# A Mamba layer and a gated linear-attention layer in one kernel: the last residual added inside TensorE's accumulation, with loads and stores of the second layer interleaved

## The chip, the cores and the metric

The kernel runs on one core of one Trainium2 chip. A core has TensorE (PE in the profile, PEld for its weight loads), VectorE (DVE), ScalarE (ACT), GpSimd (POOL) and SyncE (SP, which here only issues DMAs; SPq is its queue). Each engine takes its instructions in order and waits on semaphores. The metric is the device time of one execution in microseconds. The kernel before took 1042.97 us as the median of 3 runs (1042.48 to 1046.67).

## The reference

The input is x of shape (4, 1024, 256): four batches, 1024 steps, 256 channels. Two layers follow, each with a residual.

```python
x = x + _L0_attn_ref(_layernorm(x, axis=-1), ...)     # selective scan over the 1024 steps
x = x + _L0_ffn_ref(_layernorm(x, axis=-1), ...)      # gated linear attention

# the second layer, whose attention runs over the four batches of one step:
x = jax.nn.silu(x_prev * conv_w[:, 0] + x * conv_w[:, 1])
q = jax.nn.silu(x @ Wq); k = x @ Wk; v = x @ Wv; g = x @ Wg
...                                                    # rotary, routing to one of two slots
qk = jnp.einsum('bhld,bhmd->bhlm', q_exp, k_exp) * HDK ** (-0.5)
o = jnp.einsum('bhlm,bhmd->bhld', qk * mask, v)
o = (o - mu) / jnp.sqrt(var + EPS)
out = jax.nn.silu(g) * o.reshape(b, l, d)
return out @ Wout
```

The change touches only the very last step, `x + (... @ Wout)`, and the transfers around it.

## The kernel before

The program has three stages: a preparation of the scan's operands, the selective scan (some 650 us in the middle of the span), and the second layer, called phase F here, which begins about 850 us after the span's start and is the only part that changes.

Phase F goes over the 1024 steps in LT = 8 tiles of 128 steps. A tile holds the 128 steps on the partitions and four batches of 256 channels in the free dimension, so most of its tensors are 128x1024 in float32. Every engine has its own hand-written loop over a step number i, and works on several tiles at once in each step: tile i is the "main" one, tile i+1 is prepared, tile i-2 is finished. The order inside each loop is the program order of that engine, and nothing else reorders it. The functions the change and the prediction speak of are these.

- `phase_f_sync` (SP, L298): issues the loads of tile lt (`f_load`, L293: `y` and `base`, 512 KB each, into one of two input buffers) and the stores of the outputs. A load of tile lt waits until `f_x1` has reached lt - 1, that is until the input buffer is free.
- `x1(lt)` (POOL, L366): adds the two loaded tensors to x after the first layer, `fy[lt % 6]`. Statistics and normalisation of the second layer start from it, and it is also the residual of the end.
- POOL's loop (L400): in step i it does `rstds(i+2)`, `x1(i+3)`, `gates(i-1)` (L378, multiplies the gate of tile i-1), `values(i)` (L384, three adds of the attention sums), `residual(i-2)` (L394).
- PE's loop (L524): `gate_transposes(i-2)`, `keys_23(i)`, `transposes(i+1)`, `gates_01(i)`, `gates_23(i)`, `output(i-2)` (L515, eight matmuls with Wout into PSUM banks 6 and 7), then the projections of tile i+1.
- ACT's loop (L621): `normalise(i+1)`, `gT_copies(i-2)` (copies the transposed gated values out of PSUM for `output`), `routing(i)`, and later `evacuate(i-2)` (L615), which copies banks 6 and 7 to `fout`; `squares(i)` (L606) stands last.
- DVE's loop (L822) ends each step with `av_product(i, 0..3)` and `gated(i-1)` (L809), which waits for `gates(i-1)` on POOL. The next `gate_transposes` on PE waits for `gated`.
- Before, the residual of tiles 0 to 6 is added by POOL to the copied result (`residual`), and that of tile 7 by DVE straight from PSUM (`last_residual`, L815). The store of a tile waits for that add.

Of the kernel before, what the change touches and what calls it, by code (L numbers as in the profile page):

```python
# [21 lines left out]
ALU = mybir.AluOpType  # L22
# [3 lines left out]
B, L, D, N, R = 4, 1024, 256, 32, 64  # L26
P = 128
EPS = 1e-5
LT = L // P
# [19 lines left out]
BANK = 512  # L49
# [23 lines left out]
def build(nc, x, W_bc, W_dt, b_dt, A_log, D_param, conv_w, Wq, Wk, Wv, Wg, router_w, Wout, out):  # L73
    ctx = ExitStack()
    with ctx:
# [38 lines left out]
        ident = sb("ident", [P, P])  # L114
# [6 lines left out]
        def bank(i, n=1):  # L121
            return psum[:, i * BANK:(i + n) * BANK]
# [10 lines left out]
            f_x1 f_stats f_aggr f_veps f_rstd f_shift  # L133
            f_xn f_xnT f_tap f_conv f_xcT f_proj_v f_proj_q f_proj_k0 f_proj_k1 f_proj_k23 f_proj_g f_q f_g f_df f_th
            f_qk_prod f_qkd f_ind f_eq f_cnt f_rcp f_sm f_wt f_cf f_av f_av_sum f_sq f_sumsq f_wt2 f_gvar f_seed
            f_square f_slope f_newton f_root f_factor f_gscaled f_gated f_gT_psum f_gT f_outp f_evac f_out f_last_out""".split()
        S = {n: sem(n) for n in names}
        x_loaded = [sem(f"x_loaded{k}") for k in range(2)]
        b_stored = [sem(f"b_stored{k}") for k in range(2)]
# [7 lines left out]
        out_stored = [sem(f"out_stored{k}") for k in range(2)]  # L147
# [37 lines left out]
        FY = 6  # L185
# [112 lines left out]
        def phase_f_sync(eng):  # L298
            def load(lt):
                eng.wait_ge(S["f_x1"], lt - 1)  # L300
                f_load(eng, lt, lt % 2)

            load(2)
            m_done(eng)
            for lt in range(3, LT):
                load(lt)
            for lt in range(LT):
                if lt < LT - 1:
                    eng.wait_ge(S["f_out"], lt + 1)
                else:  # L310
                    eng.wait_ge(S["f_last_out"], 1)
                eng.dma_start(dram(out, lt * (P * D), (D, P), (L * D, B), (1, D)),
                              fout[lt % 2].rearrange("p (b d) -> p b d", b=B)).then_inc(out_stored[lt % 2], 16)
            for k in range(2):
                eng.wait_ge(out_stored[k], 16 * (LT // 2))
# [48 lines left out]
        def phase_f_pool(pool):  # L364

            def x1(lt):  # L366
                pool.wait_ge(f_loaded[lt % 2], 32 * (lt // 2 + 1))
                if lt >= FY:
                    pool.wait_ge(S["f_out"], lt - FY + 1)
                pool.tensor_tensor(fy[lt % FY], fraw[lt % 2], fbase[lt % 2], ALU.add).then_inc(S["f_x1"], 1)  # L370

            def rstds(lt):
# [18 lines left out]
                    pool.tensor_tensor(o[:, 0:n], o[:, 0:n], arena[:, AV_TMP[m]:AV_TMP[m] + n], ALU.add)\  # L391
                        .then_inc(S["f_av_sum"], 1)

            def residual(lt):  # L394
                pool.wait_ge(S["f_evac"], lt + 1)
                pool.tensor_tensor(fout[lt % 2], fout[lt % 2], fy[lt % FY], ALU.add).then_inc(S["f_out"], 1)

            x1(0)
            x1(1)
            for i in range(-2, LT + 1):  # L400
                if i + 2 < LT:
                    rstds(i + 2)
                if 2 <= i + 3 < LT:
                    x1(i + 3)
                if 0 <= i - 1 < LT:
                    gates(i - 1)
                if 0 <= i < LT:
                    values(i)
                if 0 <= i - 2:
                    residual(i - 2)  # L410

        def routing_columns(pe):

# [20 lines left out]
        def phase_f_pe(pe):  # L434
# [67 lines left out]
            def gate_transposes(lt):  # L502
                pe.wait_ge(S["f_gated"], lt + 1)
                if lt:
                    pe.wait_ge(S["f_evac"], lt)
                else:
                    pe.wait_ge(S["y_evac"], CHUNKS)
                for h in range(2):
                    for p in range(B):
                        o = 6 * BANK + (h * B + B - 1 - p) * P  # L510
                        tr = nc.tensor.transpose(psum[:, o:o + P], fgt[:, p * D + h * P:p * D + (h + 1) * P],
                                                 ident[:, :])
                    tr.then_inc(S["f_gT_psum"], 1)

            def output(lt):  # L515
                pe.wait_ge(S["f_gT"], 2 * lt + 2)
                for b in range(B):
                    for h in range(2):
                        mm = nc.tensor.matmul(psum[:, 6 * BANK + b * D:6 * BANK + (b + 1) * D],  # L519
                                              fgT[:, (h * B + b) * P:(h * B + b + 1) * P],  # L520
                                              w_out[:, h * D:(h + 1) * D], start=(h == 0), stop=(h == 1))
                mm.then_inc(S["f_outp"], 1)

            for i in range(-1, LT + 2):  # L524
# [25 lines left out]
        def phase_f_act(act):  # L550
# [64 lines left out]
            def evacuate(lt):  # L615
                act.wait_ge(S["f_outp"], lt + 1)
                if lt >= 2:
                    act.wait_ge(out_stored[lt % 2], 16 * (lt // 2))
                nc.scalar.copy(fout[lt % 2], bank(6, 2)).then_inc(S["f_evac"], 1)

            for i in range(-1, LT + 2):  # L621
                main, ahead, done = 0 <= i < LT, i + 1 < LT, 0 <= i - 2
# [10 lines left out]
                    gate_silu(i, 1)  # L633
                if ahead:
                    conv_silu(i + 1)
                if done and i - 2 < LT - 1:
                    evacuate(i - 2)
                if ahead:
                    query_silu(i + 1)
# [3 lines left out]
        def phase_f_dve(dve):  # L643
# [168 lines left out]
                    dve.wait_ge(S["f_gT_psum"], 2 * lt)  # L812
                V.tensor_tensor(fgt, fo[lt % 2], fg[lt % 2], ALU.mult).then_inc(S["f_gated"], 1)

            def last_residual():  # L815
                lt = LT - 1
                dve.wait_ge(S["f_outp"], lt + 1)
                dve.wait_ge(out_stored[lt % 2], 16 * (lt // 2))
                V.tensor_tensor(fout[lt % 2], fy[lt % FY], bank(6, 2), ALU.add).then_inc(S["f_last_out"], 1)

            dve.wait_ge(S["tables_ready"], B + 1)
            for i in range(-2, LT + 1):  # L822
                main, last = 0 <= i < LT, 0 <= i - 1
# [71 lines left out]
                        av_product(i, m)  # L895
                if last:
                    gated(i - 1)
            last_residual()

        block = ctx.enter_context(nc.Block())  # L900

# [721 lines left out]
```

## Time and profile before

| what | value |
|---|---|
| median of 3 runs | 1042.97 us |
| the profiled execution's own time | 1042.48 us |
| its span in the trace | 1040.5 us |
| PE busy | 900.3 us (87%) |
| DVE busy | 881.7 us (85%) |
| ACT busy | 456.5 us (44%) |
| POOL busy | 399.9 us (38%) |

The span is the stretch from the first to the last recorded event; the execution's own time is 2.0 us more. Busy shares are means over three stages with different limits, so phase F has to be read by itself. A timeline row gives start, duration, engine, line, operation, the tensors written and read, the shapes and a count of merged instructions; in square brackets stands how long the engine was idle before it and what ended the wait. A float32 matmul is shown as two instructions, so the eight matmuls of `output` are 16 in the trace.

### The profile page before, as it was taken

To read this page: it belongs to the slowest core of one execution; us is meant where nothing else is said; L and a number is where in the kernel's file an instruction comes from. 1 tells how busy PE (TensorE), PEld (TensorE's weight loads), DVE (VectorE), ACT (ScalarE), POOL (GpSimd) and SP (SyncE) were. 2 spreads that over 40 slices of the span, in tenths; PEclk is the share of its full clock that TensorE was granted. 3 is DMA by queue.
4 is the path that set the end of the run, shared out by engine and by line. 5 is a ranking of instruction groups with operands and counts; after the bars stand their busy time and mean duration, and the time that the engine had idled before them with its cause. 6 is when DMAs were issued, how large, how long until landed. Compare 5 with 4: busy or idle time off the path is not lost.

```text
span 1040.5 us, 22824 instructions
## 1 busy us (share of the span) xinstructions
PE 900.3 (87%) x7440; PEld 582.1 (56%) x7440; DVE 881.7 (85%) x1117; ACT 456.5 (44%) x798; POOL 399.9 (38%) x705
## 2 busy tenths in 40 slices
PE   5566453539999999999999999999999988999994
PEld 3334232425656566565665656656566536787883
DVE  6565676049999999999999999999999984899884
ACT  1554554514444444444444444444444414454541
POOL 6343551313333333333333333333333452546534
PEclk9775755569999999999999999999999998999997
DMA  9399999591211211211211211211211315110001
GB/s 324 74 151 161 195 175 130 89 173 52 70 54 50 68 52 51 66 53 53 64 54 53 62 56 52 62 56 54 60 57 53 107 55 163 41 61 21 29 33 60
DMA packets 206072, 85.74 MB, mean 82 GB/s; under 512 B 139220, under 2 KB 196052, under 8 KB 205268
## 3 DMA queue, kind: packets, MB, share of 16 engines
q1 hardware_dynamic: 206036, 85.30, 35.8%
q8 instruction: 18, 0.29, 0.1%
q14 instruction: 18, 0.15, 0.0%
HBM read 45.85 MB, written 39.42 MB: 82 GB/s over the span
## 4 chain that ended last, share of the span: by engine, by line
PE 66%; SPq 16%; DVE 8%; issue 3%; POOL 3%; ACT 2%; DMA 1%; ACTq 0%; DVEq 0%; POOLq 0%
PE psum L1291 24%; PE psum L1322 22%; PE psum L1278 10%; PE psum L450 6%; SPq L966 6%; SPq L1019 5%; DVE arena L1594 3%; POOL arena L391 2%; PE psum L519 2%; SPq L983 1%; SPq L960 1%; POOL arena L382 1%; DVE delta_mov L698 1%; ACT arena L556 1%; DMA delta_terms<-arena 1%
## 5 line engine op out<-in xcount | busy, mean ns | idle before, releaser
L1594 DVE TENSOR_TENSOR_SCAN arena<-arena,psum 128x1024 f32<-128x1024 f32 x256 | 585.4, 2287 | 8.8
L1415 ACT ACTIVATE arena<-psum 128x512 f32<-128x512 f32 x512 | 281.1, 603 | 350.3 <-PE psum L1278 307.3
L1322 PEld LDWEIGHTS psum<-du_mov,b_sta 96*128 96x128 bf16 x2048 | 199.7, 130 | 239.0 <-issue 213.9
L1322 PE MATMUL psum<-du_mov,b_sta 96*128 96x128 bf16 x2048 | 271.2, 313 | 20.3 <-DVE arena L1594 20.3
L1291 PE MATMUL psum<-arena,c_sta 128*32 128x256 f32 x2048 | 280.4, 629 | 3.0 <-DVE arena L1594 3.0
L1172 POOL TENSOR_TENSOR carry<-arena 128x64 f32<-128x64 f32 x252 | 118.8, 471 | 394.2 <-DVE arena L1594 385.7
L1278 PE MATMUL psum<-delta_mov,a_sta 96*128 96x128 bf16 x2048 | 171.7, 228 | 12.0 <-DMA delta_mov<-delta_terms 9.2
L1278 PEld LDWEIGHTS psum<-delta_mov,a_sta 96*128 96x128 bf16 x2048 | 151.8, 110 | 15.2 <-issue 9.5
L450 PE MATMUL psum<-delta_mov,arena 128*128 128x256 f32 (+6 forms) x544 | 117.1, 374 | 7.1 <-ACT arena L571 7.1
L450 PEld LDWEIGHTS psum<-delta_mov,arena 128*128 128x128 f32 x544 | 90.8, 199 | 29.1 <-ACT arena L571 8.9
L1591 DVE TENSOR_TENSOR psum<-psum,carry 128x64 f32<-128x64 f32 x256 | 54.9, 214 | 40.0 <-DMA delta_terms<-arena 40.0
L1175 POOL TENSOR_TENSOR arena<-zeros 128x64 f32<-128x64 f32 x256 | 77.6, 303 | 20.1
L1234 PE MATMUL psum<-arena 128*64 128x512 f32 x32 | 29.3, 1071 | 51.0 <-ACT arena L1363 51.0
L1291 PEld LDWEIGHTS psum<-arena,c_sta 128*32 128x32 f32 x2048 | 40.9, 108 | 32.2 <-DVE arena L1594 3.9
L1128 POOL TENSOR_TENSOR arena<-c_sta,arena 128x1024 f32<-128x1024 f32 x8 | 18.8, 2348 | 63.5 <-ACT arena L1402 63.5
L1234 PEld LDWEIGHTS psum<-arena 128*64 128x64 f32 x32 | 6.0, 217 | 63.8 <-ACT arena L1363 53.9
L391 POOL TENSOR_TENSOR arena<-arena 128x768 f32<-128x768 f32 (+2 forms) x24 | 36.0, 1501 | 8.9 <-DVE arena L747 6.6
L382 POOL TENSOR_TENSOR arena<-arena,delta_mov 128x1024 f32<-128x1024 f32 x8 | 15.5, 1933 | 60.5 <-DVE delta_mov L806 60.5
L1472 DVE BATCH_NORM_STATS2 arena<-arena 128x6 f32<-128x256 f32 x32 | 11.2, 411 | 28.1 <-DMA arena<-in_L_attn_x 28.0
L693 DVE TENSOR_TENSOR arena<-arena,psum 128x512 f32<-128x512 f32 (+3 forms) x32 | 14.3, 481 | 23.5 <-ACT delta_mov L587 12.0
L519 PE MATMUL psum<-delta_mov,arena 128*128 128x256 f32 x128 | 31.3, 401 | 2.8 <-ACT arena L613 2.8
L1210 PE MATMUL psum<-ident,arena 128*128 128x128 f32 x64 | 15.6, 391 | 17.6 <-DVE arena L1541 12.0
(142 smaller groups left out, 762.9 us busy)
## 6 DMA issues: line engine op xcount, KB each, us to landing
du_terms<-arena SPq DMA_DIRECT2D x48, 256.0 KB, 3.8
du_mov<-du_terms SPq DMA_DIRECT2D x128, 96.0 KB
b_terms<-delta_mov SPq DMA_DIRECT2D x6, 1024.0 KB, 11.0
delta_terms<-arena SPq DMA_DIRECT2D x48, 128.0 KB, 5.2
delta_mov<-delta_terms SPq DMA_DIRECT2D x128, 48.0 KB
b_sta<-b_terms SPq DMA_DIRECT2D x64, 96.0 KB
arena<-in_L_attn_x SPq DMA_DIRECT2D x8, 512.0 KB, 5.4
base<-arena SPq DMA_DIRECT2D x8, 512.0 KB, 4.5
```

The costliest lines, as they stand in the source:

```text
L391: pool.tensor_tensor(o[:, 0:n], o[:, 0:n], arena[:, AV_TMP[m]:AV_TMP[m] + n], ALU.add)\
L450: mm = nc.tensor.matmul(psum[:, at:at + n], xc, w_all[:, h * WCOLS + col:h * WCOLS + col + n], start=(h == 0), stop=(h == 1))
L519: mm = nc.tensor.matmul(psum[:, 6 * BANK + b * D:6 * BANK + (b + 1) * D], fgT[:, (h * B + b) * P:(h * B + b + 1) * P], w_out[:, h * D:(h + ...
L966: sp_.dma_start(dram(scratch_d, s * per_term + offset, *dims_), part(which)).then_inc(count, 16)
L1172: ins = pool.tensor_tensor(carry[:, g, :], seg[:, :, 0], before[:, :, TS - 1], ALU.mult)
L1175: pool.tensor_tensor(seg[:, :, 0], zeros[:, :], zeros[:, :], ALU.add)\
L1278: mm = nc.tensor.matmul(psum[:, (4 + u % 2) * BANK + i * P:(4 + u % 2) * BANK + (i + 1) * P], a_sta[0:ROWS, dg * P:(dg + 1) * P], sub(delt ...
L1291: mm = nc.tensor.matmul(psum[32 * j:32 * j + 32, (6 + k) * BANK:(6 + k) * BANK + D], c_sta[k][:, t * 32:(t + 1) * 32], sub(arena, 0, P, (2 ...
L1322: mm = nc.tensor.matmul(sub(psum, 0, P, o, (4, 4), (TS, GD // 2)), b_sta[k][0:ROWS, (s * 4 + tg) * P:(s * 4 + tg + 1) * P], sub(du_mov[k], ...
L1415: nc.scalar.activation(sub(arena, 0, P, k * CHUNK_ELEMS + u * 16 * TS, (TS, 16), (D * TS, SUBS), (1, TS)), sub(psum, 0, P, (4 + u % 2) * B ...
L1591: nc.vector.tensor_tensor(firsts, firsts, carry[:, g, :], ALU.add)\
L1594: nc.vector.tensor_tensor_scan(state[s][:, seg], decay[k][:, (s * D + g * GD) * TS:(s * D + (g + 1) * GD) * TS], psum[:, 2 * (step % 2) * ...
```

## The change

Five edits, all in phase F.

1. `output(lt)` on PE first issues two matmuls of the identity with `fy` (128x512 each, one per PSUM bank), and the eight matmuls with Wout accumulate on top. The residual is so part of the result in PSUM.
2. POOL's `residual` and DVE's `last_residual` are gone. `x1(6)` and `x1(7)` wait for `f_outp` where they waited for `f_out`.
3. `evacuate` on ACT is two copies of 128x512 in place of one of 128x1024, and is done for tile 7 too.
4. The store of a tile waits for the second of these copies (`f_evac` at 2 lt + 2).
5. On SP the loads of tiles 4 to 7 are no longer all ahead of the first store: the order is load 4, store 0, load 5, store 1, load 6, store 2, load 7, store 3, and then the stores 4 to 7.

```diff
             load(2)
             m_done(eng)
-            for lt in range(3, LT):
-                load(lt)
+            load(3)
             for lt in range(LT):
-                if lt < LT - 1:
-                    eng.wait_ge(S["f_out"], lt + 1)
-                else:
-                    eng.wait_ge(S["f_last_out"], 1)
+                if lt + 4 < LT:
+                    load(lt + 4)
+                eng.wait_ge(S["f_evac"], 2 * lt + 2)
                 eng.dma_start(dram(out, lt * (P * D), (D, P), (L * D, B), (1, D)),
                               fout[lt % 2].rearrange("p (b d) -> p b d", b=B)).then_inc(out_stored[lt % 2], 16)
...
                 if lt >= FY:
-                    pool.wait_ge(S["f_out"], lt - FY + 1)
+                    pool.wait_ge(S["f_outp"], lt - FY + 1)
...
-            def residual(lt):
-                pool.wait_ge(S["f_evac"], lt + 1)
-                pool.tensor_tensor(fout[lt % 2], fout[lt % 2], fy[lt % FY], ALU.add).then_inc(S["f_out"], 1)
...
-                if 0 <= i - 2:
-                    residual(i - 2)
...
                 if lt:
-                    pe.wait_ge(S["f_evac"], lt)
+                    pe.wait_ge(S["f_evac"], 2 * lt)
...
             def output(lt):
                 pe.wait_ge(S["f_gT"], 2 * lt + 2)
+                for half in range(2):
+                    nc.tensor.matmul(bank(6 + half), ident[:, :], fy[lt % FY][:, half * BANK:(half + 1) * BANK],
+                                     start=True, stop=False, skip_group_check=True)
                 for b in range(B):
                     for h in range(2):
                         mm = nc.tensor.matmul(psum[:, 6 * BANK + b * D:6 * BANK + (b + 1) * D],
                                               fgT[:, (h * B + b) * P:(h * B + b + 1) * P],
-                                              w_out[:, h * D:(h + 1) * D], start=(h == 0), stop=(h == 1))
+                                              w_out[:, h * D:(h + 1) * D], start=False, stop=(h == 1),
+                                              skip_group_check=True)
                 mm.then_inc(S["f_outp"], 1)
...
-                nc.scalar.copy(fout[lt % 2], bank(6, 2)).then_inc(S["f_evac"], 1)
+                for half in range(2):
+                    nc.scalar.copy(fout[lt % 2][:, half * BANK:(half + 1) * BANK], bank(6 + half))\
+                        .then_inc(S["f_evac"], 1)
...
-                if done and i - 2 < LT - 1:
+                if done:
                     evacuate(i - 2)
...
-            def last_residual():
-                lt = LT - 1
-                dve.wait_ge(S["f_outp"], lt + 1)
-                dve.wait_ge(out_stored[lt % 2], 16 * (lt // 2))
-                V.tensor_tensor(fout[lt % 2], fy[lt % FY], bank(6, 2), ALU.add).then_inc(S["f_last_out"], 1)
```

The order on three engines shows where things now stand. In these rows `du_mov0` is the memory that holds the two input buffers, `out_0` is the output, and the lines of the changed kernel are some 9 lower from L400 on.

SP, the end of its program in the kernel before: the loads of tiles 6 and 7, then all eight stores.

```order
L295 DMA du_mov0<-y 128x4x256 [waits f_x1]
L295 DMA du_mov0<-base 128x4x256
L295 DMA du_mov0<-y 128x4x256 [waits f_x1]
L295 DMA du_mov0<-base 128x4x256
L312 DMA out_0<-arena 128x4x256 [waits f_out] x7
L312 DMA out_0<-arena 128x4x256 [waits f_last_out]
```

The same loads in the changed kernel, where L310 are the stores (of tile 1, tile 2, and then tiles 3 to 7).

```order
L310 DMA out_0<-arena 128x4x256 [waits f_evac]
L295 DMA du_mov0<-y 128x4x256 [waits f_x1]
L295 DMA du_mov0<-base 128x4x256
L310 DMA out_0<-arena 128x4x256 [waits f_evac]
L295 DMA du_mov0<-y 128x4x256 [waits f_x1]
L295 DMA du_mov0<-base 128x4x256
L310 DMA out_0<-arena 128x4x256 [waits f_evac] x5
```

Each of the loads 5, 6 and 7 now stands behind a store that waits for ACT's copies of tile 0, 1 and 2.

POOL, from the last add of `values(2)` to the first of `values(3)`, before: L391 `values`, L396 `residual`, L376 `rstds`, L370 `x1(6)`, L382 `gates(2)`.

```order
L391 TENSOR_TENSOR arena<-arena 128x256 [waits f_av_sum,f_av]
L396 TENSOR_TENSOR arena<-arena 128x1024 [waits f_evac]
L376 TENSOR_TENSOR delta_mov1<-delta_mov1,delta_mov0 128x4 [waits f_xn,f_veps]
L370 TENSOR_TENSOR arena<-du_mov0 128x1024 [waits f_out,f_loaded0]
L382 TENSOR_TENSOR arena<-arena,delta_mov1 128x1024 [waits f_g,f_factor]
L391 TENSOR_TENSOR arena<-arena 128x768 [waits f_av]
```

And now, with the lines L389, L374, L368 and L380 for the same four functions:

```order
L389 TENSOR_TENSOR arena<-arena 128x256 [waits f_av_sum,f_av]
L374 TENSOR_TENSOR delta_mov1<-delta_mov1,delta_mov0 128x4 [waits f_xn,f_veps]
L368 TENSOR_TENSOR arena<-du_mov0 128x1024 [waits f_outp,f_loaded0]
L380 TENSOR_TENSOR arena<-arena,delta_mov1 128x1024 [waits f_g,f_factor]
L389 TENSOR_TENSOR arena<-arena 128x768 [waits f_av]
```

The add of the residual is gone, and `x1`, which waits for a load (`f_loaded0`), still stands ahead of `gates`.

PE, around `output` in one step, before (L519 is `output`, L450 the projections):

```order
L450 MATMUL psum<-delta_mov0,arena 128x256 x3
L519 MATMUL psum<-delta_mov0,arena 128x256 [waits f_gT]
L519 MATMUL psum<-delta_mov0,arena 128x256 x7
L450 MATMUL psum<-delta_mov0,arena 128x128 [waits f_g,f_xcT]
L450 MATMUL psum<-delta_mov0,arena 128x128 x7
```

And now, where L510 are the two matmuls of the identity and L514 the eight with Wout:

```order
L442 MATMUL psum<-delta_mov0,arena 128x256 x3
L510 MATMUL psum<-arena,ident 128x512 [waits f_gT]
L510 MATMUL psum<-arena,ident 128x512
L514 MATMUL psum<-delta_mov0,arena 128x256 x8
L442 MATMUL psum<-delta_mov0,arena 128x128 [waits f_g,f_xcT]
L442 MATMUL psum<-delta_mov0,arena 128x128 x7
```

Two matmuls of 512 columns are new behind the wait for `f_gT`, in each of eight steps.

## Rows read from the trace of the kernel before

**Rows 1.** Windows: us, busy time and count of each engine, PE clock, DMA share, GB/s.
```profile
908.40:927.20 18.80, 18.80 (x102) 15.77 (x100) 16.10 (x49) 9.06 (x18) 10.39 (x7) 1.00 0.18 57
927.20:946.10 18.90, 18.90 (x102) 15.68 (x101) 17.99 (x45) 8.74 (x18) 11.25 (x8) 1.00 0.08 28
946.10:966.00 19.90, 19.62 (x102) 15.66 (x101) 18.86 (x51) 9.75 (x19) 12.26 (x8) 1.00 0.08 28
```

**Rows 2.** Timeline of POOL in step i = 2: start us, us, instruction, idle before.
```profile
907.69 1.02 POOL L376 TENSOR_TENSOR delta_mov<-delta_mov 128x4 f32<-128x4 f32 x1 [1.24 <-DVE delta_mov L671]
908.68 2.36 POOL L370 TENSOR_TENSOR arena<-du_mov 128x1024 f32<-128x1024 f32 x1
919.17 1.93 POOL L382 TENSOR_TENSOR arena<-arena,delta_mov 128x1024 f32<-128x1024 f32 x1 [8.12 <-DVE delta_mov L806]
921.06 4.90 POOL L391 TENSOR_TENSOR arena<-arena 128x768 f32<-128x768 f32 x3
925.91 2.37 POOL L396 TENSOR_TENSOR arena<-arena 128x1024 f32<-128x1024 f32 x1
```

**Rows 3.** Timeline of SP's queue: the two DMAs of load 5.
```profile
876.06 0.37 SPq L295 DMA_DIRECT2D du_mov<-y  x1
876.47 0.60 SPq L295 DMA_DIRECT2D du_mov<-base  x1
```

**Rows 4.** Timeline of PE around the outputs of tiles 0 and 1.
```profile
915.08 3.62 PE L519 MATMUL psum<-delta_mov,arena 128*128 128x256 f32 x16
918.54 8.91 PE L450 MATMUL psum<-delta_mov,arena 128*128 128x128 f32 x44
927.28 1.04 PE L511 MATMUL psum<-ident,arena 128*128 128x128 f32 x8
933.89 3.62 PE L519 MATMUL psum<-delta_mov,arena 128*128 128x256 f32 x16
```

**Rows 5.** Matmuls by form: line, shapes, xcount, busy us, mean ns, idle before.
```profile
L450 PE MATMUL psum<-delta_mov,arena 128*128 128x512 f32 x32 | 15.8, 618 | 0.0
```

**Rows 6.** Timeline of ACT and DVE between tile 0's copy and tile 1's output.
```profile
918.74 1.01 ACT L619 COPY arena<-psum 128x1024 f32<-128x1024 f32 x1 [1.27 <-PE psum L519]
921.13 2.81 DVE L813 TENSOR_TENSOR arena<-arena 128x1024 f32<-128x1024 f32 x1 [0.26 <-POOL arena L382]
925.99 1.06 ACT L606 ACTIVATE arena<-arena 128x1024 f32<-128x1024 f32 x1 [4.87 <-POOL arena L391]
926.95 2.06 ACT L556 ACTIVATE arena<-arena,delta_mov 128x256 f32<-128x256 f32 x4
928.92 1.04 ACT L613 COPY arena<-psum 128x512 f32<-128x512 f32 x2
930.44 3.62 PE L450 MATMUL psum<-delta_mov,arena 128*128 128x256 f32 x16
```

**Rows 7.** DMA issues of phase F (KB, median us to landing); landing of all L295.
```profile
du_mov<-base SPq DMA_DIRECT2D x6, 512.0 KB, 5.2
DMA to landing us min/median/max: 3.6/4.8/7.3
```

**Rows 8.** Windows: one microsecond while load 5 lands, columns as in rows 1.
```profile
879.00:880.00 1.00, 0.37 (x2) 0.00 (x0) 1.00 (x3) 0.59 (x2) 0.00 (x0) 1.00 1.08 384
```

**Rows 9.** L671 of DVE: duration min/median/max in ns.
```profile
L671 DVE TENSOR_SCALAR delta_mov<-delta_mov x8: 170/171/1534, 852.4 to 966.4; 128x4 f32<-128x4 f32 x8
```

**Rows 10.** Timeline: tile 3's copy, and the end of the span.
```profile
977.00 1.01 ACT L619 COPY arena<-psum 128x1024 f32<-128x1024 f32 x1 [0.91 <-PE psum L519]
...
1019.18 1.97 PE L511 MATMUL psum<-ident,arena 128*128 128x128 f32 x8 [5.29 <-DVE arena L813]
...
1023.22 5.91 PE L519 MATMUL psum<-delta_mov,arena 128*128 128x256 f32 x16 [2.07 <-ACT arena L613]
...
1035.88 1.22 DVE L819 TENSOR_TENSOR arena<-arena,psum 128x1024 f32<-128x1024 f32 x1 [5.79 <-PE psum L519]
```

**Rows 11.** Windows late in phase F: the clock after PE's idle time, columns as in rows 1.
```profile
1018.00:1019.00 1.00, 0.00 (x0) 0.00 (x0) 1.00 (x1) 0.00 (x0) 0.86 (x2) 0.50 0.00 0
```

More of the change, by code:

```diff
@@ L135, in build @@
             f_qk_prod f_qkd f_ind f_eq f_cnt f_rcp f_sm f_wt f_cf f_av f_av_sum f_sq f_sumsq f_wt2 f_gvar f_seed
-            f_square f_slope f_newton f_root f_factor f_gscaled f_gated f_gT_psum f_gT f_outp f_evac f_out f_last_out""".split()
+            f_square f_slope f_newton f_root f_factor f_gscaled f_gated f_gT_psum f_gT f_outp f_evac""".split()
         S = {n: sem(n) for n in names}
@@ L897, in phase_f_dve @@
                     gated(i - 1)
-            last_residual()
         block = ctx.enter_context(nc.Block())
```

## Prediction

> **What bounds the kernel now.** Only phase F changes, so I cut it by windows first, one per step. The reader is to see in [rows 1] that PE is busy in every microsecond of steps i = 2 and 3 (18.80 of 18.80, 18.90 of 18.90) at full clock, and in 19.62 of 19.90 in step 4, where DVE is close behind with 18.86. So PE sets the pace, one step costs 18.8 to 18.9 us, and step 4, with 1.0 us more, is DVE's. POOL is busy for 10 to 12 us of a step. Then I read POOL's timeline, because the change removes work there and leaves a wait for a load: in step 2 it does `rstds(4)` at 907.69, `x1(5)` at 908.68 without any wait, and `gates(1)` at 919.17 [rows 2]. Next SP's queue: the base half of load 5, which `x1(5)` needs, is issued at 876.47 [rows 3] and so has 32 us to land. Last the chain from `gates(1)` to the next output: `gated(1)` on DVE 921.13, the sums on POOL until 925.96, `squares` 925.99, `normalise` 926.95, `gT_copies` 928.92, the gate projections of PE 930.44, `output(1)` 933.89 [rows 2, 4, 6].
>
> **Edit 1, the identity matmuls: slower, 1.73 us each step on PE.** The eight matmuls of `output(0)` run from 915.08 until the next group starts at 918.54 [rows 4], 3.46 us for 8 x 256 = 2048 columns. Two matmuls of 512 columns in the same type are 1024 columns: 1.73 us. From below, eight transposes of 128 columns take 1.04 us [rows 4]; from above, four instructions at the 618 ns of a 128x512 one [rows 5] are 2.47 us. I take 1.73, because the row is the same operation in the same place. They stand behind the wait for `f_gT`, so no idle time of PE before that wait hides them, except where PE waits afterwards anyway: after `output(5)` PE is idle for 5.29 us [rows 10], which hides all of that one.
>
> **Edit 2, POOL's and DVE's adds go.** POOL's add takes 2.37 us a tile [rows 2], and nothing waits for it but the store and the `rstds` behind it. What it costs DVE shows in [rows 9]: the 128x4 operation L671 takes 171 ns as a rule and 1534 ns at most, which is when it lies under POOL's add. By program order the statistics of tiles 5, 6 and 7 (steps 3 to 5) are those that run beside an add. That is 1.36 us of DVE in three steps, and it counts only where DVE is the bound, as in step 4: there the step falls from 19.9 to PE's 18.9. For two such steps, 4 and 5, that is 2 us. The Trainium skill (SBUF — State Buffer, "Who interferes with whom") says that a DVE operation that can go into a two-port mode and a GpSimd instruction exclude each other on a shared port for the whole instruction; by that rule the 1534 ns are a lock, and all of it would come back. The row agrees, and the 2 us are already what it comes to.
>
> **Edit 3 and 4, the copies.** Two copies of 128x512 take 1.04 us (`gT_copies`, the same form) against 1.01 for the one [rows 6]: nothing. For tile 7 they replace 1.22 us of DVE [rows 10]: nothing again, as ACT begins some 0.2 us after PE's last matmul.
>
> **Edit 5, the loads: this decides.** Load 5 used to be issued when its buffer was free. Now it stands on SP behind store 0, which waits for both copies of tile 0 in step 2. And in the same step 2 POOL wants `x1(5)` ahead of `gates(1)`. Queued behind that wait on POOL are `gates(1)` and `values(2)`; `gated(1)` on DVE waits for the first, `squares(2)` on ACT for the second, and PE's next `gate_transposes(1)` for `gated(1)`. Step by step:
> - `evacuate(0)` started at 918.74 [rows 6]; PE is 1.73 later: 920.47, and ends 1.04 later: 921.51.
> - SP issues the store (0.37 us, as a load's DMA [rows 3]) and the y half; the base half is issued 0.8 us after the copies. It lands 5.2 us later in the median [rows 7]. The store's 0.52 MB go first through the same 16 DMA engines; at 384 GB/s [rows 8] that is 1.4 us, of which 0.4 pass before the loads are issued. 6.0 without and 7.0 with the whole of it: I take 6.7. Bounds: 0.8 + 4.8 = 5.6 and 0.8 + 7.3 = 8.1 [rows 7].
> - `x1(5)` takes 2.36 us [rows 2]: `gates(1)` starts at 921.51 + 6.7 + 2.4 = 930.6, where it was 919.17. It is 11.4 us late, far more than any slack: PE goes on until its projections of tile 3 end, about 929.1 (927.28 + 1.73 [rows 4]), and then waits for `gated(1)`, which ends at 930.6 + 4.8 = 935.4 (921.13 + 2.81 less 919.17 [rows 2, 6]). PE is idle for some 6 us.
> - From `gates(1)` to the copies of tile 1: before, `gT_copies` end at 929.96, 10.8 us after 919.17. PE's gate projections can start then, 0.2 later (it started 930.44 because PE itself was late [rows 6]); they last 3.45 (930.44 to 933.89), the identity 1.73, `output` 3.46, the copies 0.2 + 1.04. Together 20.8 us.
> - One turn of this loop, from copies to copies, is 6.7 + 2.4 + 20.8 = 29.9 us against PE's 18.9 before. It turns three times: copies 0 to load 5 to copies 1, then through loads 6 and 7 to copies 3. Nothing is made up in between, because each load hangs on the copies of the step just done.
> - PE is at half clock after such a gap: after the 5.29 us at the end the granted clock is 0.50 (1.2 GHz) [rows 11], and `output(6)` takes 5.91 us in place of 3.62 [rows 10]. But after the gap the path goes over POOL and ACT for 5 us while PE does its transposes and keys, which are then the slow ones. I take 0.5 us a turn, bounds 0 and 2.3. A turn is 30.4.
>
> The Trainium skill (TensorE: Matmul & The Clock Gate, "HAM oscillation — how this bites in real kernels") describes this case: a loop whose DMA wait drops the clock in every turn. The trace agrees that a gap of this size ends at 1.2 GHz.
>
> **The sum**, against the profiled execution (1042.48 us, span 1040.5). Copies 0 end at 921.5, copies 3 at 921.5 + 3 x 30.4 = 1012.7; they ended at 978.0 (977.00 + 1.01 [rows 10]). That is +34.7. That steps 4 and 5 were DVE's is inside this. Behind it `output(4)`, `output(6)` and `output(7)` are on the path with 1.73 each, `output(5)` is hidden: +5.2. Sum +39.9, so 1082.4 us. The execution lies 0.5 us under the median of the runs, far less than the terms are uncertain. With all low bounds (1.04 for the identity, 5.6, clock 0) a turn is 27.9, copies 3 end near 1004.5 and the sum is +30, 1072; with all high ones (2.47, 8.1, 2.3) a turn is 34.3, and the sum +55, 1097.
>
> **Rivals.**
> - *No stall.* The loads come in time after all. For it: load 5 has 32 us of slack today [rows 3]. Against it: the store ahead of it waits for something that ends at 921.5, after POOL wanted the data (908.68). Then PE's 1.73 count in outputs 0 to 4, 6 and 7 (12.1 us), less 2 in steps 4 and 5: 1052.6.
> - *One stall, then it runs free.* The first turn costs 30.4, the later loads are early enough and PE paces with 18.9 + 1.73 = 20.6. For it: x1 is only wanted at the next step. Against it: that step's x1 stands at its start again and its load behind its own copies. Copies 3 at 921.5 + 30.4 + 41.2 = 993.1: +15.1 + 5.2, so 1063.
> - *The cold clock is on the path.* 2.3 us in each turn in place of 0.5, as the skill's section would have it if the slow work stood on the path: three times 1.8 more, 1088. For it: a gap in every turn. Against: PE waits for ACT behind its cold transposes.
> - *Not slower.* The identity matmuls pass beside the others for nearly nothing and no load is late, and what is left is POOL's relief of DVE: steps 4 and 5 fall to 18.9. It decides as soon as the identity costs under 0.3 us a tile. For it: L671's 1534 ns [rows 9]. Against: PE is full in [rows 1], and a float32 column has its price in [rows 4]. 1042.5 - 2 = 1040.5.
>
> **How the numbers follow.** What this kernel's measurement can tell from no change is 0.5%, 5.2 us. Forecast 0.72, cold clock 0.15, one stall 0.05, no stall 0.05, not slower 0.03. The predicted time is the forecast's, 1082.4. The forecast and the cold clock hold 0.87; their bounds end at 1072 and 1097, and as not all terms go one way at once I end the range at 1094: 1072 to 1094. The stall-less cases stay outside. All cases but the last are slower by over 0.5%: 0.96. The last is within 0.5%: 0.03, and 0.01 is left for faster.
>
> **What will show it.** POOL's `x1` (L368 there) waits for a DMA, 8 us or so, in steps 2, 3 and 4, and not again. `gates` follows at once on it, three times. PE's idle time before L503 is some 6 us in steps 3 to 5, with a clock of 0.50 in each. The start of tile copies 0, 1, 2, 3 on ACT is 30 us apart, and 20.7 from 3 to 4. The identity takes 1.7 us between the last gate projection and the first matmul with Wout. L671 is 171 ns in all eight. I am wrong if `x1` never waits, if the copies are 20 us apart at once, or if the base half of a load lands in much under 5 us behind a store.

## The result and the profile after

The changed kernel takes 1083.59 us (median of 4 runs, 1081.23 to 1086.44) against 1044.61 us of the kernel before: a ratio of 1.0375, with a 95% interval of 1.0338 to 1.0411. It is slower by 39 us. The profiled execution took 1081.63 us, its span is 1079.9 us. The prediction was 1082.4 us, with a range of 1072 to 1094.

The page of the changed kernel, its span and the busy time of each engine:

```profile
span 1079.9 us, 22889 instructions
## 1 busy us (share of the span) xinstructions
PE 919.4 (85%) x7472; PEld 591.4 (55%) x7472; DVE 873.3 (81%) x1116; ACT 458.6 (42%) x807; POOL 384.4 (36%) x698
```

PE gained 19.1 us of work, DVE lost 8.4 and POOL 15.5, and yet the span is 39.4 us longer. Busy time can't say why: the time is in waits.

POOL's timeline from step 2 to step 4 shows them (L374 `rstds`, L368 `x1`, L380 `gates`, L389 `values`; it answers to [rows 2]):

```profile
906.45 1.02 POOL L374 TENSOR_TENSOR delta_mov<-delta_mov 128x4 f32<-128x4 f32 x1 [1.17 <-DVE delta_mov L669]
928.56 2.34 POOL L368 TENSOR_TENSOR arena<-du_mov 128x1024 f32<-128x1024 f32 x1 [21.09 <-DMA du_mov<-base]
930.85 1.93 POOL L380 TENSOR_TENSOR arena<-arena,delta_mov 128x1024 f32<-128x1024 f32 x1
932.74 4.88 POOL L389 TENSOR_TENSOR arena<-arena 128x768 f32<-128x768 f32 x3
...
958.69 2.34 POOL L368 TENSOR_TENSOR arena<-du_mov 128x1024 f32<-128x1024 f32 x1 [18.97 <-DMA du_mov<-base]
960.99 1.93 POOL L380 TENSOR_TENSOR arena<-arena,delta_mov 128x1024 f32<-128x1024 f32 x1
...
989.10 2.34 POOL L368 TENSOR_TENSOR arena<-du_mov 128x1024 f32<-128x1024 f32 x1 [19.25 <-DMA du_mov<-base]
991.40 1.93 POOL L380 TENSOR_TENSOR arena<-arena,delta_mov 128x1024 f32<-128x1024 f32 x1
```

Three times `x1` waits some 20 us for the base half of a load, and each time `gates` follows at once. Before, `x1(5)` started with no wait at 908.68 and `gates(1)` at 919.17 [rows 2].

SP's queue tells why the load is late (L310 is the store; it answers to [rows 3]):

```profile
920.31 0.38 SPq L310 DMA_DIRECT2D out<-arena  x1
920.74 0.51 SPq L295 DMA_DIRECT2D du_mov<-y  x1
921.28 1.06 SPq L295 DMA_DIRECT2D du_mov<-base  x1
...
952.82 1.05 SPq L295 DMA_DIRECT2D du_mov<-base  x1
```

The base half of load 5 is issued at 921.28, where it was issued at 876.47 before [rows 3]. It goes out right behind the store, which waited for ACT's copies.

ACT's timeline gives the clock of the loop. The first row is the second `routing` copy of step 0, which I use as a mark below; the others are the copies of tiles 0 to 4 (L616; they answer to the copy in [rows 6] and [rows 10]):

```profile
873.91 0.19 ACT L583 COPY delta_mov<-psum 128x32 f32<-128x32 f32 x1 [4.13 <-PE psum L442]
...
919.21 1.07 ACT L616 COPY arena<-psum 128x512 f32<-128x512 f32 x2 [2.98 <-PE psum L514]
...
950.75 1.07 ACT L616 COPY arena<-psum 128x512 f32<-128x512 f32 x2 [2.62 <-PE psum L514]
...
981.03 1.07 ACT L616 COPY arena<-psum 128x512 f32<-128x512 f32 x2 [2.77 <-PE psum L514]
...
1011.30 1.07 ACT L616 COPY arena<-psum 128x512 f32<-128x512 f32 x2 [2.62 <-PE psum L514]
...
1031.83 1.07 ACT L616 COPY arena<-psum 128x512 f32<-128x512 f32 x2 [3.06 <-PE psum L514]
```

The copies are 31.5, 30.3 and 30.3 us apart, and 20.5 from tile 3 to tile 4, when no load is outstanding any more.

The same mark in the kernel before:

```profile
875.08 0.18 ACT L587 COPY delta_mov<-psum 128x32 f32<-128x32 f32 x1 [4.13 <-PE psum L450]
```

The mark is worth having. The two stages ahead of phase F are the same in all kernels of this study, but in their traces it lies anywhere from 872.35 to 886.33 us. Spans of single executions therefore differ by more than most effects here, so I compare the stretch from the mark to the end. It carries what was changed and one thing more, TensorE's clock, told below the table; each kernel has one trace. It is 165.42 us before (1040.5 - 875.08) and 205.99 after (1079.9 - 873.91): +40.6. Cut at the copies of tiles 0 and 3 (us, each from the start of the copy):

| kernel | mark to copy 0 | copy 0 to copy 3 | copy 3 to the end | sum |
|---|---|---|---|---|
| before | 43.7 | 58.3 | 63.5 | 165.4 |
| changed | 45.3 | 92.1 | 68.6 | 206.0 |
| loads first | 44.5 | 61.6 | 68.6 | 174.7 |
| no identity | 43.7 | 85.3 | 63.7 | 192.7 |
| neither | 42.8 | 56.9 | 63.2 | 163.0 |
| x1 last | 47.2 | 64.4 | 69.5 | 181.1 |
| one ahead | 45.4 | 61.6 | 68.8 | 175.8 |
| load before store | 45.4 | 88.3 | 68.9 | 202.6 |
| add later | 43.7 | 60.6 | 64.1 | 168.4 |

The first column differs by 0.8 to 0.9 us where nothing was changed: 43.7 before and 42.8 with neither edit; 45.3 in the changed kernel and 44.5 with the loads first. The reason is the clock in step 1. PE is idle there for some 2.3 us ahead of its projections in every kernel (2.8 us in the one called x1 last). Then the granted clock stays at 1.00 (2.4 GHz) in loads first and neither, and falls to 0.50 (1.2 GHz) for about 3 us in the others, for about 6 us in x1 last. Windows at the start of those projections (before, loads first, x1 last; columns as in [rows 1]):

```profile
898.00:901.00 3.00, 2.97 (x14) 2.97 (x15) 3.00 (x8) 0.00 (x0) 1.32 (x1) 0.50 0.03 5
...
895.30:898.30 3.00, 3.00 (x19) 2.46 (x20) 3.00 (x8) 0.60 (x1) 1.36 (x1) 1.00 0.02 5
...
909.70:914.70 5.00, 4.98 (x18) 4.25 (x19) 4.75 (x9) 0.60 (x1) 3.33 (x2) 0.50 0.01 3
```

So a comparison of loads first or neither with another kernel contains 0.8 to 0.9 us of clock, which no edit here is shown to cause.

PE's timeline around the first of the three turns (L510 the identity, L514 `output`, L503 `gate_transposes`, L435 `transposes`; it answers to [rows 4]):

```profile
913.84 1.88 PE L510 MATMUL psum<-arena,ident 128*128 128x512 f32 x4
915.55 3.62 PE L514 MATMUL psum<-delta_mov,arena 128*128 128x256 f32 x16
919.01 8.91 PE L442 MATMUL psum<-delta_mov,arena 128*128 128x128 f32 x44
935.68 1.97 PE L503 MATMUL psum<-ident,arena 128*128 128x128 f32 x8 [7.76 <-DVE arena L811]
937.44 2.98 PE L442 MATMUL psum<-delta_mov,arena 128*128 128x144 f32 x8
940.73 1.22 PE L435 MATMUL psum<-ident,arena 128*128 128x128 f32 x8 [0.31 <-ACT arena L552]
941.85 3.69 PE L442 MATMUL psum<-delta_mov,arena 128*128 128x256 f32 x16
```

The identity starts at 913.84 and the next group at 915.55: 1.71 us. Then PE is idle for 7.76 us, waiting for `gated(1)` on DVE (L811). It comes back at half clock: the eight transposes take 1.97 us in place of 1.04 [rows 4].

Windows of the second turn and of one microsecond in the gap ahead of the first (PE, PEld, DVE, ACT, POOL busy, PE clock, DMA share, GB/s; they answer to [rows 1] and [rows 11]):

```profile
935.70:965.80 30.10, 23.45 (x104) 18.24 (x104) 16.68 (x51) 9.73 (x19) 9.76 (x7) 0.84 0.17 52
...
934.00:935.00 1.00, 0.00 (x0) 0.00 (x0) 1.00 (x1) 0.00 (x0) 0.86 (x2) 0.50 0.00 0
```

No engine is full any more: PE is busy 23.45 of 30.10 us, DVE 16.68. The step has become a chain.

### The profile page after: what moved, and what is told of

It reads as the page before. It is cut to its first block, busy times and chain, and to the rows that moved or that the text cites. A ratio compares the mean times of both kernels' runs of the same rounds, so it can differ in the third digit from the quotient of the medians.

```text
span 1079.9 us, 22889 instructions
## 1 busy us (share of the span) xinstructions
PE 919.4 (85%) x7472; PEld 591.4 (55%) x7472; DVE 873.3 (81%) x1116; ACT 458.6 (42%) x807; POOL 384.4 (36%) x698
## 3 DMA queue, kind: packets, MB, share of 16 engines
q1 hardware_dynamic: 206036, 85.30, 33.8%
## 4 chain that ended last, share of the span: by engine, by line
PE 63%; SPq 15%; issue 8%; DVE 7%; POOL 4%; ACT 2%; DMA 1%; ACTq 0%; POOLq 0%; DVEq 0%
PE psum L1282 23%; PE psum L1313 21%; PE psum L1269 10%; SPq L957 6%; SPq L1010 5%; PE psum L442 5%; DVE arena L1585 3%; POOL arena L389 2%; SPq L974 1%; PE psum L514 1%; SPq L951 1%; POOL arena L380 1%; PE psum L510 1%; POOL arena L368 1%; DMA delta_terms<-arena 0%
## 5 line engine op out<-in xcount | busy, mean ns | idle before, releaser
L1313 PE MATMUL psum<-du_mov,b_sta 96*128 96x128 bf16 x2048 | 271.8, 313 | 20.2 <-DVE arena L1585 20.1
L442 PE MATMUL psum<-delta_mov,arena 128*128 128x256 f32 (+6 forms) x544 | 119.9, 381 | 7.2 <-ACT arena L567 7.2
L442 PEld LDWEIGHTS psum<-delta_mov,arena 128*128 128x128 f32 x544 | 93.6, 205 | 28.4 <-ACT arena L567 8.2
L1166 POOL TENSOR_TENSOR arena<-zeros 128x64 f32<-128x64 f32 x256 | 78.1, 305 | 20.1
L1282 PEld LDWEIGHTS psum<-arena,c_sta 128*32 128x32 f32 x2048 | 40.8, 108 | 31.5 <-issue 3.1
L811 DVE TENSOR_TENSOR arena<-arena 128x1024 f32<-128x1024 f32 x8 | 20.9, 2611 | 39.3 <-POOL arena L380 39.3
L368 POOL TENSOR_TENSOR arena<-du_mov 128x1024 f32<-128x1024 f32 x8 | 18.8, 2356 | 64.5 <-DMA du_mov<-base 64.5
L691 DVE TENSOR_TENSOR arena<-arena,psum 128x512 f32<-128x512 f32 (+3 forms) x32 | 14.5, 483 | 32.1 <-ACT delta_mov L583 19.1
L389 POOL TENSOR_TENSOR arena<-arena 128x768 f32<-128x768 f32 (+2 forms) x24 | 36.0, 1500 | 8.9 <-DVE arena L745 6.6
L602 ACT ACTIVATE arena<-arena 128x1024 f32<-128x1024 f32 x8 | 8.5, 1057 | 63.9 <-POOL arena L389 63.9
```

Source lines behind the costliest of these rows:

```text
L442: mm = nc.tensor.matmul(psum[:, at:at + n], xc, w_all[:, h * WCOLS + col:h * WCOLS + col + n], start=(h == 0), stop=(h == 1))
L1166: pool.tensor_tensor(seg[:, :, 0], zeros[:, :], zeros[:, :], ALU.add)\
L1282: mm = nc.tensor.matmul(psum[32 * j:32 * j + 32, (6 + k) * BANK:(6 + k) * BANK + D], c_sta[k][:, t * 32:(t + 1) * 32], sub(arena, 0, P, (2 ...
L1313: mm = nc.tensor.matmul(sub(psum, 0, P, o, (4, 4), (TS, GD // 2)), b_sta[k][0:ROWS, (s * 4 + tg) * P:(s * 4 + tg + 1) * P], sub(du_mov[k], ...
```

## The experiments

Theory A is that of the prediction: `x1` waits on POOL for a load that hangs on the copies of the same step, with `gates` behind it, and PE pays 1.7 us for the identity beside it. Theory B: the identity matmuls alone cost the time.

**Loads first.** All loads ahead of the first store again, the rest as changed.

```diff
-            load(3)
-            for lt in range(LT):
-                if lt + 4 < LT:
-                    load(lt + 4)
+            for lt in range(3, LT):
+                load(lt)
+            for lt in range(LT):
```

> The changed kernel with all loads ahead of the first store again, as before; identity matmuls, halved copies and the missing adds stay. Theory A (the turn of late load, x1 and gates on GpSimd costs the time, the identity 1.73 us on each output that TensorE's path holds): x1 never waits in steps 2 to 4, outputs start 20.6 us apart, +10 us over the kernel before, so 1052 to 1055, ratio about 1.010. Theory B (the identity matmuls, by their wait for f_gT and by opening the accumulation, cost the time): it stays near 1083, ratio about 1.037.

Measured: ratio 1.0094 (1.0078 to 1.0111), 1055.4 us against 1045.1. In ACT's timeline the copies of tiles 0 to 3:

```profile
916.86 1.07 ACT L615 COPY arena<-psum 128x512 f32<-128x512 f32 x2 [2.63 <-PE psum L513]
...
937.39 1.07 ACT L615 COPY arena<-psum 128x512 f32<-128x512 f32 x2 [2.99 <-PE psum L513]
...
957.92 1.07 ACT L615 COPY arena<-psum 128x512 f32<-128x512 f32 x2 [2.98 <-PE psum L513]
...
978.45 1.07 ACT L615 COPY arena<-psum 128x512 f32<-128x512 f32 x2 [2.99 <-PE psum L513]
```

They are 20.53 us apart, three times. The order on SP alone is worth 31.3 of the 40.6 us (206.0 - 174.7), or 30.5 without the 0.8 of the clock. Theory B falls as the whole cause.

**No identity.** The loads as in the change, the two matmuls of the identity left out (and with them the second residual).

```diff
-                for half in range(2):
-                    nc.tensor.matmul(bank(6 + half), ident[:, :], fy[lt % FY][...], start=True, stop=False, ...)
...
-                                              w_out[:, h * D:(h + 1) * D], start=False, stop=(h == 1), ...)
+                                              w_out[:, h * D:(h + 1) * D], start=(h == 0), stop=(h == 1))
```

> The changed kernel without the two identity matmuls, loads interleaved with stores as in the change; the second residual is left out of the result. Theory A: the late loads still stall GpSimd three times, a turn is 30.6 less 1.73 = 28.9 us, the whole 12 us below the changed kernel, 1069 to 1073, ratio about 1.026. Theory B: back to the kernel before, 1043.

Measured: ratio 1.0261 (1.0244 to 1.0278), 1073.5 us. Tiles 0 and 1 in ACT's timeline:

```profile
923.30 1.07 ACT L612 COPY arena<-psum 128x512 f32<-128x512 f32 x2 [1.26 <-PE psum L511]
...
951.59 1.07 ACT L612 COPY arena<-psum 128x512 f32<-128x512 f32 x2 [0.91 <-PE psum L511]
```

A turn is 28.3 us (then 28.5 and 28.6), 0.3 to 0.6 below what was expected. From the mark the kernel lies 13.3 us below the changed one; the medians of the whole time differ by 10.1 us (1083.6 - 1073.5), where 12 were expected.

**Neither.** Both edits undone, so the second residual is missing and costs nothing.

> The changed kernel without the identity matmuls and with all loads first; the second residual is left out, so this is what phase F costs if the residual were free. Theory A: TensorE paces with 18.9 us a step, VectorE's 128x4 operation is 0.17 us in all eight tiles, about 2 us below the kernel before, ratio 0.998. Theory C (GpSimd's add was worth nothing to VectorE): ratio 1.000, step 4 still 19.8 us.

Measured: ratio 0.9989 (0.9975 to 1.0003). From the mark it is 2.4 us shorter than before; 0.9 of that lies ahead of copy 0 and is the clock. Tiles 0 and 1:

```profile
929.12 1.07 ACT L611 COPY arena<-psum 128x512 f32<-128x512 f32 x2 [0.92 <-PE psum L510]
...
948.10 1.07 ACT L611 COPY arena<-psum 128x512 f32<-128x512 f32 x2 [0.92 <-PE psum L510]
```

Every step is 18.98 us, also the two that took 19.6 and 19.8 before. The four kernels make a square from the mark. Without the clock's part the load order costs 30.5 us with the identity and 28.8 without (29.7 - 0.9); the identity costs 13.3 with the late loads and 11.7 without, and there both sides of each pair have the same clock. The two costs nearly add. The 1.6 us between 13.3 and 11.7 are the first turn's load: it takes 8.3 us from the end of the copies to `x1` with the identity and 6.7 without. That POOL without its add is worth something to DVE is seen in the trace (theory C expected 19.8 us in step 4; which operation gains is told under add later); as a time of the whole kernel the interval still touches 1.

**x1 last.** Loads as late as in the change, but on POOL `x1` stands behind `gates` and `values`.

```diff
-                if 2 <= i + 3 < LT:
-                    x1(i + 3)
                 if 0 <= i - 1 < LT:
                     gates(i - 1)
                 if 0 <= i < LT:
                     values(i)
+                if 2 <= i + 3 < LT:
+                    x1(i + 3)
```

> The changed kernel, loads as late as in the change, but on GpSimd x1 of tile i+3 stands behind gates and values of the step, no longer ahead of them. Theory A: the lateness of the load mattered because gates and values stood behind it; now x1(5) waits only some 2 us, a turn is about 21 us and the whole is some 3 us above the kernel with loads first, 1055 to 1058, ratio 1.012. Theory D (the statistics that need x1 hold VectorE up all the same): a turn stays over 27 us, ratio over 1.03.

Measured: ratio 1.0116 (1.0099 to 1.0133), 1060.3 us. The six runs lie from 1056.5 to 1069.9 us, and the plain quotient of the medians would be 1.0145, so the trace is the better witness here. `x1(5)` and `x1(6)` in POOL's timeline:

```profile
941.39 2.36 POOL L368 TENSOR_TENSOR arena<-du_mov 128x1024 f32<-128x1024 f32 x1 [2.39 <-DMA du_mov<-base]
...
963.01 2.37 POOL L368 TENSOR_TENSOR arena<-du_mov 128x1024 f32<-128x1024 f32 x1 [1.31 <-DMA du_mov<-base]
```

The wait shrinks from 21 us to 2.4 and less, and a turn is 21.4, 21.6 and 21.5 us. The load is as late as it was, and 25 of the 31 us are gone (206.0 - 181.1). What made the late load dear was what stood behind it on an in-order engine. The time of the median is 2 us above what I had expected. In the table 2.7 us of the difference to loads first lie ahead of copy 0, where no load is late. By the trace it is mostly the clock of step 1: the projections behind PE's idle time start 0.5 us later from the mark and take 11.97 us, where loads first needs 9.0 at full clock for the same 44 matmuls.

**One ahead.** Loads and stores interleaved, each load one place earlier.

```diff
             load(3)
+            load(4)
             for lt in range(LT):
-                if lt + 4 < LT:
-                    load(lt + 4)
+                if lt + 5 < LT:
+                    load(lt + 5)
```

> The changed kernel with the loads still interleaved with the stores, but each one place earlier: loads 3, 4 and 5 first, then store 0, load 6, store 1, load 7, store 2. Theory A: x1 of the tile is wanted one step later than its load is issued, 7.7 us after the copies it waits behind, and a load takes 6.9 us, so there is no wait and the kernel is like the one with all loads first, ratio 1.009 to 1.012, outputs 20.5 us apart. Theory E (any load behind a store stalls): two turns of 30 us stay, ratio near 1.028.

Measured: ratio 1.010 (1.0066 to 1.0135). `x1(6)` and `x1(7)` in POOL's timeline:

```profile
935.23 2.37 POOL L369 TENSOR_TENSOR arena<-du_mov 128x1024 f32<-128x1024 f32 x1 [0.89 <-DMA du_mov<-base]
...
954.84 2.36 POOL L369 TENSOR_TENSOR arena<-du_mov 128x1024 f32<-128x1024 f32 x1
```

One wait of 0.9 us is left and costs nothing: copies 0 to 3 take 61.6 us, to a tenth what they take with the loads first. (The load took 8.6 us from the end of the copies, not the 6.9 expected; the 1.1 us more from the mark are 0.9 of the clock and 0.2 behind copy 3.) A load behind a store does no harm; a load behind the store of the step that wants it does.

**Load before store.** The load one place earlier as in the last, but behind the wait for the copies, and ahead of the store.

```diff
             load(3)
+            load(4)
             for lt in range(LT):
-                if lt + 4 < LT:
-                    load(lt + 4)
                 eng.wait_ge(S["f_evac"], 2 * lt + 2)
+                if lt + 5 < LT:
+                    load(lt + 5)
                 eng.dma_start(dram(out, ...), fout[lt % 2]...)
```

> The changed kernel with load lt+5 issued after the wait for the copies of tile lt, but ahead of its store instead of behind it. Theory A: the load hangs on the same wait, so three turns remain; only the store's issue (0.4 us) and its 1.4 us of transfer drop out, x1 starts 5.6 us after the copies in place of 6.9 to 8.3, a turn is 29.0 us and the kernel 4 to 6 us faster than the changed one, ratio 1.032 to 1.034. Theory F (the store in front is what makes the load late): ratio near 1.010.

Measured: ratio 1.0352 (1.0323 to 1.0381), 1082.3 us. Load 5 and load 6 in SP's timeline, then the `x1` they feed in POOL's:

```profile
925.25 0.51 SPq L295 DMA_DIRECT2D du_mov<-base  x1
...
954.76 0.51 SPq L295 DMA_DIRECT2D du_mov<-base  x1
```
```profile
931.05 2.34 POOL L369 TENSOR_TENSOR arena<-du_mov 128x1024 f32<-128x1024 f32 x1 [19.05 <-DMA du_mov<-base]
...
960.42 2.35 POOL L369 TENSOR_TENSOR arena<-du_mov 128x1024 f32<-128x1024 f32 x1 [18.21 <-DMA du_mov<-base]
```

A turn is 29.5, 29.4 and 29.4 us, so theory F falls: the store in front is worth 1 to 2 us a turn, the wait in front of both the rest. The gain was smaller than expected: 3.4 us less than the changed kernel from the mark (206.0 - 202.6) and 1.3 by the medians, where 4 to 6 were expected, and the ratio lies above the 1.032 to 1.034 of theory A. `x1` starts 6.2 and 6.1 us after the copies, not 5.6. With no store in front, only the y half, `x1` starts 5.8 and 5.7 us after the base half's issue (925.25 to 931.05, 954.76 to 960.42).

**Add later.** The kernel before, all its work kept, with POOL's add of the residual one step later, between `rstds` and `x1`. This was the try at a kernel faster than both.

```diff
+                if 0 <= i - 3:
+                    residual(i - 3)
                 if 2 <= i + 3 < LT:
                     x1(i + 3)
...
-                if 0 <= i - 2:
+                if i == LT:
                     residual(i - 2)
```

> The kernel before, in which GpSimd adds the residual of a tile one step later, between rstds and x1, so that it no longer lies beside the statistics of VectorE. All work is kept. Theory A: VectorE's 128x4 operation takes 0.17 us in all tiles, steps 4 and 5 fall from 19.8 to 19 us, ratio 0.998 (0.997 to 1.000). Theory C (the add then meets another operation of VectorE and costs as much there): ratio 1.000 to 1.001.

Measured: ratio 1.002 (0.9995 to 1.0046). Nothing gained, and 2.9 us more from the mark. DVE's timeline (the 128x4 and the 128x64 operation), and POOL's `x1`:

```profile
931.69 0.17 DVE L673 TENSOR_SCALAR delta_mov<-delta_mov 128x4 f32<-128x4 f32 x1
...
935.68 2.16 DVE L705 TENSOR_SCALAR delta_mov<-delta_mov 128x64 f32<-128x64 f32 x1
```
```profile
935.44 2.35 POOL L370 TENSOR_TENSOR arena<-du_mov 128x1024 f32<-128x1024 f32 x1
```

The 128x4 operation is short, as theory A says, but now `x1` is pushed over the 128x64 one, which grows to 2.16 us. It ends with `x1` (935.68 + 2.16 = 937.84, 935.44 + 2.35 = 937.79). In the kernel before the same operation met the tail of `x1` and took 1.02. DVE's rows there in step 3, and in step 6, where nothing is held:

```profile
926.77 1.53 DVE L671 TENSOR_SCALAR delta_mov<-delta_mov 128x4 f32<-128x4 f32 x1
...
930.22 0.62 DVE L693 TENSOR_TENSOR arena<-arena,psum 128x256 f32<-128x256 f32 x2 [0.66 <-ACT delta_mov L587]
930.76 1.02 DVE L703 TENSOR_SCALAR delta_mov<-delta_mov 128x64 f32<-128x64 f32 x1
...
988.85 0.62 DVE L693 TENSOR_TENSOR arena<-arena,psum 128x256 f32<-128x256 f32 x2 [1.93 <-ACT delta_mov L587]
```

These rows show which of the two holds costs time. The 1.36 us of the 128x4 operation (1.53 in place of 0.17) fall in front of a wait of DVE for ACT, and that wait shrinks from 1.93 to 0.66 us: the hold is nearly free. The 0.83 us of the 128x64 operation stand behind that wait. From one 128x64 operation to the next DVE takes 18.98 us in the kernel before, and 19.82 twice, each time behind a held one (starts 911.78, 930.76, 950.58, 970.40, 989.38). In this run it takes 19.0 and twice 20.96 (starts 916.68, 935.68, 956.64, 977.60, 996.58), the whole 1.97 us of the longer hold. Theory C was right, the conflict moved, and the place it moved to is the dear one. Theory A's short 128x4 operation gained nothing. With the residual free the kernel is only 2.4 us shorter, 0.9 of it the clock, so little more than 1.5 us was to be won at the residual, and of the kernels measured the one before remains the fastest that does the whole work.

## Why the prediction was right, and where it was off

*The loop and its three turns: right, and shown.* Cause and place are told apart by undoing the load order (31.3 us back, 0.8 of it the clock), by taking `gates` from behind `x1` (25 us back), and by issuing the load one place earlier (30.2 back). With the load ahead of the store, but behind the same wait, the three turns stay.

*The sum, in the cuts of the table.* Mark to copy 0: 1.73 expected, 1.6 measured. Copy 0 to copy 3: 34.7 less the 1.73 already counted is 33.0 expected, 33.8 measured. Copy 3 to the end: 5.2 expected, 5.1 measured. Together 39.9 and 40.6.

*The load's landing: undersized.* From the end of the copies to `x1` I took 6.7 us; it is 8.3 in the first turn (920.28 to 928.56), above my bound of 8.1, and 6.9 and 7.0 in the others. The issue comes 1.0 us after the copies where I had 0.8. Why the first is longer is open: without the identity it was 6.7, 6.9 and 7.0. The trace only shows that its last 2 us move next to nothing (33 and 18 GB/s from 926.28 to 928.28, 332 in the microsecond before).

*From `gates` to the end of the copies: oversized by little.* 20.8 and 0.5 for the clock expected; 930.85 to 951.82 is 20.97, and the others are 21.1 and 21.0. The two misses nearly cancel.

*The cold clock: right that it comes, and nearly off the path.* The granted clock is 0.50 in each of the three gaps, and PE needs 1.97 us for what took 1.04. But PE waits for ACT's `normalise` again before `transposes` (0.31 us, 0.31 and 1.20 in the three turns), and the gate projections start 1.12 us after `transposes` (940.73 to 941.85) where 0.87 is usual (929.57 to 930.44 before). On the path even less is seen: the stretch from `gates` to the end of the copies is 0.2 to 0.3 us longer than the 20.8 summed without any clock, and I had 0.5. The Trainium skill (TensorE: Matmul & The Clock Gate, "HAM oscillation — how this bites in real kernels") warns of a loop with a DMA wait that cools the clock each turn; the trace shows the cooling, and that here it falls on work that waits for ACT anyway. The rival with 2.3 us a turn falls. Where the cold work does stand on the path, in step 1, half clock for about 3 us cost 0.8 to 0.9 us at copy 0 (the table), in the kernel before as in the changed one.

*The identity: right.* 1.71 us in PE's timeline against 1.73. From the mark to the end it costs 11.7 to 13.3 us, for eight tiles less the hidden one 12.1 expected; the 13.3 hold the longer first landing.

*The relief of DVE: wrong in its cause, near in size by luck.* I priced the 1.36 us hold of L671 in the steps where DVE is the bound, 2 us in all. The hold was nearly free there, as DVE waits for ACT behind it (0.66 us in place of 1.93). What cost the time was a second hold that I had at nothing: POOL's add pushed `x1` back over L703, 0.83 us in steps 3 and 4, and each lengthened a step from 18.98 to 19.82 us, 1.7 us together. Between the copies it shows as 1.5 us (the two steps of 19.6 and 19.8 us became 18.98); the rest of the 2.4 us from the mark is the clock. In the trace of the changed kernel L671 has become L669 and is short in all tiles (ns, min/median/max, against [rows 9]), as foretold:

```profile
L669 DVE TENSOR_SCALAR delta_mov<-delta_mov x8: 170/170/171, 852.1 to 999.0; 128x4 f32<-128x4 f32 x8
```

*Where a statement was wrong.* I wrote that `x1` would wait 8 us or so. It waits 21.1, 19.0 and 19.3. PE's idle time before L503 is 7.8, 6.4 and 6.5 us, for some 6 foretold. POOL reaches `x1` right behind `rstds`, long before the copies; I had put down the time from the copies to the data as if it were POOL's idle time. The sum did not use it, since only the start of `gates` counts. And in the first turn `gates` is 12.9 us late from the mark (930.85 - 873.91 = 56.9 against 919.17 - 875.08 = 44.1) where I had 11.4; the difference is the landing. The low end of the range has a slip as well: by its own terms a turn is 28.1 us, not 27.9 (5.6 + 2.4 + 20.1), which moves the end by less than 1 us.

## What to carry to other kernels

When a load is moved behind a store on one queue, look for what the store waits for and in which step the consumer of the load stands. If the store's wait ends after the consumer is wanted, a loop closes, and each turn takes the whole way round, here 30.3 to 31.5 us. Then look at what is queued behind the consumer on its own engine: here a wait of 2 us and one of 21 us were the same late load, and the place of one instruction made the difference. Work moved from an engine with slack to the engine that sets the pace cost its full duration here, 1.7 us of TensorE for an add that GpSimd did beside it.

## What the runs showed of the hardware that was not expected

- VectorE's small operations can be held up by a GpSimd add for nearly its whole length: a 128x64 TENSOR_SCALAR took 2.16 us in place of 0.19 and ended together with `x1`. The Trainium skill (SBUF — State Buffer, "Who interferes with whom") says that the one that starts first keeps the shared port for its whole instruction; the trace agrees. What the prediction did not have is that a hold costs nothing in front of a wait and its full length behind it, so that moving the add only chose a dearer victim.
- On SP the base half's DMA took 1.05 us to issue when it came third, behind a store and the y half, where it took 0.51 as the second (921.28 against 925.25). The third place alone isn't the reason: with the load before the store, the store came third and took 0.51 (925.80). The cause is open.
- The same idle time of PE, 2.3 us in step 1 after the same work, was followed by a granted clock of 0.50 in six traces and of 1.00 in two. A difference of a microsecond between two traces can be this and not the edit.
- The stages that are the same in all kernels varied by 14 us between executions, and phase F by little: the 20.53 us of a step repeat to a hundredth in two kernels. A mark inside the program told effects of 1 to 3 us apart which the whole time could not, but only after the clock had been read beside it.
